# Four pairs instead of eight single basis copies in the edge stage of a graph network

**Profile.** The page is one execution under the profiler, slowest core; times in us unless marked ns, Lnnn a source line. Parts: engine busy times, 40 slices in busy tenths (PEclk is TensorE's granted clock), DMA queues, the critical chain, the costliest instruction groups (busy, mean ns, idle before and its releaser), DMA issues.

```text
span 7701.8 us, 144104 instructions
## 1 busy us (share of the span) xinstructions
PE 7334.8 (95%) x45898; PEld 4571.6 (59%) x45898; DVE 3019.7 (39%) x5942; ACT 2266.4 (29%) x3688; POOL 1792.2 (23%) x1656
## 2 busy tenths in 40 slices
PE   1789999999999999998799999999999999999999
PEld 0467777777777777776555555555555555555554
DVE  5477777777777777775400000111100000111000
ACT  1446666666666666664000000000000000000000
POOL 2055555555555555553000000000000000000000
PEclk9589999999999999998799999999999999999999
DMA  4233333333333333334578788787888888888776
GB/s 135 68 93 101 105 103 105 105 105 102 104 103 105 105 105 101 105 103 95 176 274 282 265 280 279 267 279 276 281 294 288 295 288 294 288 294 288 267 269 220
DMA packets 759772, 1480.70 MB, mean 192 GB/s; under 512 B 117588, under 2 KB 148884, under 8 KB 759575
## 3 DMA queue, kind: packets, MB, share of 16 engines
q1 hardware_dynamic: 706376, 1370.45, 51.7%
q0 software_dynamic: 52352, 108.63, 5.8%
q10 hardware_dynamic: 946, 0.26, 0.0%
HBM read 1298.81 MB, written 180.32 MB: 192 GB/s over the span
## 4 chain that ended last, share of the span: by engine, by line
PE 51%; DVE 0%; SPq 0%; issue 0%; DMA 0%; DVEq 0%; ACT 0%
PE ps_a L1351 47%; PE ps_t L1395 1%; PE ps_t L1397 1%; PE ps_t L1394 1%; PE ps_t L1363 1%; PE ps_t L1399 0%; PE ps_t L1378 0%; PE ps_t L1379 0%; SPq L1081 0%; DVE h L99 0%; DVE tmp L1219 0%; DVE sq L106 0%; DVE sq L95 0%; DVE xc L94 0%; DVE small L96 0%
## 5 line engine op out<-in xcount | busy, mean ns | idle before, releaser
L1351 PE MATMUL ps_a<-ring,table 128*128 128x448 fp8e4 x19208 | 3655.3, 353 | 43.6 <-DVE table L107 43.6
L1351 PEld LDWEIGHTS ps_a<-ring,table 128*128 128x128 f16 x19208 | 1881.6, 98 | 1793.3 <-DVE table L107 44.8
L660 POOL DMA_INDIRECT gathered<-u_source,plan x1576 | 1713.6, 1087 | 1672.6 <-PE ps_u L882 1054.0
L700 ACT CAST unit<-ps_c 128x490 fp8e4<-128x490 f32 (+1 forms) x2548 | 1693.0, 664 | 1249.3 <-PE ps_c L858 1203.3
L918 PEld LDWEIGHTS ps_m<-M_sb,z 128*128 128x128 f32 x9408 | 1168.5, 193 | 206.9 <-issue 201.7
L918 PE MATMUL ps_m<-M_sb,z 128*128 128x64 f32 x9408 | 1281.4, 280 | 0.0
L1175 ACT COPY agg<-ps_a 128x448 f32<-128x448 f32 x196 | 104.3, 532 | 2929.7 <-PE ps_a L1351 2929.7
L1149 POOL COPY hst<-h 128x896 f32 x28 | 27.0, 963 | 3926.7 <-PE ps_t L1363 2462.0
L858 PE MATMUL ps_c<-cell_hot,lane_hot 128*128 128x490 f16 x2548 | 924.2, 375 | 0.0
L767 DVE TENSOR_TENSOR z<-ps_b,u 128x512 f32<-128x512 f32 x1184 | 812.8, 687 | 258.1 <-ACT u L689 145.7
L759 DVE TENSOR_SCALAR cell_hot<-iota_n,cell 128x490 f16<-128x490 f16 x2561 | 819.5, 357 | 145.1 <-PE ps_c L858 138.3
(11 more groups left out here) (222 smaller groups left out, 3646.6 us busy)
## 6 DMA issues: line engine op xcount, KB each, us to landing
ring<-counts SPq DMA_DIRECT2D x392, 1848.0 KB, 7.3
ring<-counts SPq DMA_DIRECT2D x196, 1792.0 KB, 7.1
counts<-unit SPq DMA_DIRECT2D x196, 784.0 KB, 3.3
dst_all<-dst_local SPq DMA_DIRECT2D x198, 256.0 KB, 3.0
gathered<-u_source,plan POOLq DMA_INDIRECT x1576
window<-u_target SPq DMA_DIRECT2D x396, 32.0 KB, 2.9
uv<-in_basisT SPq DMA_DIRECT2D x8, 792.0 KB, 5.3
basis<-basis_halves SPq DMA_DIRECT2D x198, 32.0 KB, 2.7
```

The lines of the kernel that those rows point to most:

```text
L660: pool.indirect_dma_start(gathered[q][:, i, :, :].rearrange("p s d -> p (s d)"), None, Us, bass.IndirectOffsetOnAxis(ap=T["plan"][:, at:at ...
L700: nc.scalar.copy(unit[q][:, :, BD * i:BD * i + n], got[:, :, 0:n], saturate=False).then_inc(S["emptied"], 1)
L1351: last = mm(ps_a[:, b, 0:BC].rearrange("p (u c) -> p u c", u=BU), table[n % 2][:, k, :], cells, start=(k == 0), stop=(k == TILES - 1))
```

**Starting point.**

| quantity | before |
|---|---|
| median of 3 runs | 7689.73 us (7686.27 to 7706.94) |
| the profiled execution's own time, its span | 7703.52 us, 7701.8 us |
| PE busy over the span | 7334.8 us (95%) |
| DVE busy, ACT busy, POOL busy | 3019.7 us (39%), 2266.4 us (29%), 1792.2 us (23%) |
| 2,900 us of the edge stage (400 to 3300 us): PE, DVE, ACT, POOL busy | 2861.44, 2165.62, 1763.58, 1552.83 us |
| the same stretch: granted TensorE clock, DMA share | 0.99, 0.33 |
| L891 (basis copy, 16 rows x 512 columns) | 1576 matmuls, 388 ns each |
| L858 (count product, 128 rows x 490 columns) | 2548 matmuls, 375 ns each |

**Reference program.**

```python
p1 = jnp.tanh(p @ pp_W1 + pp_b1) @ pp_W2 + pp_b2
inter = jnp.concatenate([p1[idx_i], p1[idx_j]], axis=-1)
inter = inter @ pi_W1 + pi_b1
inter = inter @ pi_W2 + pi_b2
inter = inter @ pi_W3
inter = inter.reshape(inter.shape[0], D, N_BASIS)
i1 = jnp.einsum('ecb,eb->ec', inter, basis)        # 8 basis numbers for each edge
i1 = jnp.tanh(i1 @ ii_W1 + ii_b1) @ ii_W2 + ii_b2
out = jax.ops.segment_sum(i1, idx_j, num_segments=p1.shape[0])
```

**Modification.** In each group the basis copies are issued two at a time: copies 0 and 1 after both joins and counts 0 and 1; copies 2 and 3 after both halves of the message sum and counts 2 and 3; copies 4 and 5 after the second block of weight products and its count; copies 6 and 7 after the fifth. Number, operands and waits of each copy are the same, and the other engines' programs are unchanged.

```diff
                         for h in range(2):
                             join(*following, h)
-                            copy_basis(*following, h)
                             count(g, q, [h])
-                        for h in range(2):
-                            sum_half(1 - q, t + q, g, h)
-                            copy_basis(*following, 2 + h)
-                            count(g, q, [2 + h])
+                        copy_basis(*following, 0)
+                        copy_basis(*following, 1)
+                        sum_half(1 - q, t + q, g, 0)
+                        count(g, q, [2])
+                        sum_half(1 - q, t + q, g, 1)
+                        count(g, q, [3])
+                        copy_basis(*following, 2)
+                        copy_basis(*following, 3)
                         pe.wait_ge(S[f"tanh{1 - q}"], t + q)
                         pe.sem_inc(S["passed"], 1)
                         mm(ps_m[:, :, :].rearrange("p t d -> p (t d)"), T["bias_ones"][:, :], T["bias_rows"][:, :, :].rearrange("p t d -> p (t d)"), start=True, stop=False)
...
                             count(g, q, [4 + i])
-                            if i < 4:
-                                copy_basis(*following, 4 + i)
+                            if i in (1, 4):
+                                n = 4 if i == 1 else 6
+                                copy_basis(*following, n)
+                                copy_basis(*following, n + 1)
                         count(g, q, [UB - 1])
```

**Effect.** The kernel now needs 2.6% less time.

With the copies in pairs the kernel takes 7496.46 us (median of 8 executions, 7481.05 to 7504.66) against 7692.68 us before (8 executions, 7686.11 to 7706.94). The ratio is 0.9741, with a 95% interval of 0.9728 to 0.9753: about 199 us less. The profiled execution took 7493.41 us by its own time.

A forecast was written before the change was run, and what follows sets the result against it. The prediction took the edge stage to be bound by TensorE's own stream. Its sum: 7690 - 186 (passages removed) + 25 (new waits) = 7529, about 7530 us, with a range of 7490 to 7610 us.

The forecast's parts named there:

- Main cause: TensorE in the edge stage: passing between 128-row and 16-row products costs time, read as weight loads not hidden behind running products.
- The term that was mis-sized: TensorE's passages in each group: 9 to 10 removed at 0.1 us each, about 0.95 us a group, 186 us.
- The number of passages left: Passages per group between products of different row counts: four pairs leave eight or nine of 18.
- The allowance for new waits, 25 us: Later copies 6 and 7 delay VectorE's multiplication about 1.2 us; 0.13 us a group, 25 us, allowed for waits.
- The length of one group, 16.43 us: One edge-stage group before the change, read from 2004.21 to 2020.64 us, with 196 groups in all.
- The way to slower, VectorE as the longer loop (7745 us): VectorE's chain, its copies late, takes 16.7 us a group instead of 16.43: about 7745 us; slower given 0.05.

**Why the prediction was right, and where its terms were off.**

The prediction was 7530 us with a range of 7490 to 7610; measured were 7496.46 us, near its lower edge.

- **Main cause, forecast and shown.** The gain of 199 us comes from passages of TensorE between products whose weights have 128 rows and products whose weights have another number of rows (16 for the copies). At each passage the next weight load does not run behind the product in progress but waits for its end: the load of a 16-row copy starts with the copy itself, that of a 128-row copy 0.20 us ahead of it. The change takes 9 of 18 such passages out of each group of 1,024 edges. Two further kernels show it. In the old order, but with copies of 128 rows, 112 of them zero, there are no passages at the copies, and the kernel takes 7356.01 us, 329 us less than before. In the paired order with the same 128-row copies it takes 7361.08 us, so there pairing changes nothing. The Trainium skill, "TensorEngine Tiling (Array Packing)", "Tiling Modes", says that changing the tiling mode drains TensorE. This kernel asks for no tiling; that a change of the row count acts like such a change fits the traces, with 0.10 us at each entry into a copy, but no run here shows that it is one.
- **The term that was mis-sized.** The prediction priced every passage at 0.1 us, in and out, and came to about 0.95 us a group, 186 us. An entry is that: 0.30 us from a count (the product of 490 columns) to a copy instead of 0.20. The way back into an f16 product also costs 0.10, but the way back into the f32 blocks costs 0.2: the copy holds 0.32 instead of 0.22 us, and the block behind it lasts 0.94 us instead of 0.83. Two more kernels pair half of the copies each. With copies 0 to 3 alone in pairs (their way back led to f16 products; five passages less) a group at full clock shrank by 0.43 us; with copies 4 to 7 alone in pairs (followed by f32 blocks; four passages less) by 0.60 us, and that kernel took 7572.56 us. The prices add up to the same. For copies 4 to 7 there are two entries and two ways back into f32 less, 0.2 + 0.4 = 0.60 us. For copies 0 to 3 there are five passages of 0.1 us less, but the first pair now leads into the f32 message sum, which takes 0.53 us instead of 0.47: 0.44 us. Together that is 1.04 us a group, 204 us; 1.03 us were measured.
- **The number of passages left** was put at eight or nine of 18. It is nine: from the 16-row copies to the 33-row bias product there is a passage too. The bias product's weight load starts only with the product, and the pair in front of it holds 0.58 us, not less than the 0.53 of a pair in front of 128-row products.
- **The allowance for new waits, 25 us, was too large.** The seventh multiplication of VectorE did start later, by 1.37 us within its group (forecast about 1.2), and the eighth no longer waited, as forecast. But VectorE still idles 0.89 us before the next group's first multiplication, so it never becomes the limit; all that can be such a wait on TensorE is 0.03 to 0.05 us at the pair of copies 2 and 3 (0.56 and 0.58 us in the two groups of a step, against 0.53), at most 10 us in all. The two terms erred to the same side, so they did not cancel: 18 us too little gain and at least 15 us too much loss make up the 33 us by which the time lies under 7530. That left it only 6 us inside the range.
- **The length of one group, 16.43 us,** was read from the longer of two kinds: the other has no 0.36 us of issue, and the mean is 16.27. The sum used only differences, so this did no harm.
- **The way to slower, VectorE as the longer loop (7745 us),** did not come: VectorE's busy time per group, some 12 us (2165.62 us in 2,900 us of the edge stage), left it enough room. It does come in part once TensorE needs only 14.3 us a group, as with single 128-row copies, where the groups last 14.6 us and about 60 us were given back to waits for its multiplications.

**What to carry to other kernels.**

Look at the distance between starts, not at durations: a product with few contraction rows between full ones costs two borders, here 0.1 us on the way in and 0.1 to 0.2 us on the way out, together as much as the 0.22 us that its 512 columns take. Grouping such products halves the borders; filling their operands with zero rows up to 128 removes them, and was worth 329 us here instead of 199, for two fills at the start. Check the granted clock of every stage before a slower time is put down to the edit: the order that pairs copies 0 to 3 alone saved 0.43 us a group at full clock and still took 7797.36 us, 112 us more than the kernel before.

**What the hardware showed that was not expected.**

- With only copies 0 to 3 paired (7797.36 us), the granted TensorE clock fell to 1.2 GHz for 17 us at intervals of 150 or 198 us throughout the edge stage (mean 0.94 over 400 to 3100 us), in a stretch where TensorE was busy 98.8% of the time and never idle for longer than 0.41 us; the paired kernel, where it did not fall, was busy 98.7%. All four executions of this kernel show a low clock over the whole span (0.945 to 0.954; the kernel before on the same chip 0.975 to 0.978), so it belongs to this order and not to one execution. What the engines did shortly before a fall looks like what they did elsewhere (TensorE busy for 16.59 of 17 us, against 16.64); why this order is hit, and its close relatives are not, stays open.
- A weight load of 16 rows takes hardly less than one of 128 rows (0.091 against 0.098 us), so the small product saves nothing there.
- The order can cost a block of f32 products time without any wait being recorded: behind a copy the block is shown with 1.10 us, behind a count with 1.00, and the profile counts the 0.1 us as busy time of TensorE.
